# TensorE runs a step's background item ahead of the step's value groups, with a new table of places

**Profile.** The page is one execution under the profiler, slowest core; times in us unless marked ns, Lnnn a source line. Parts: engine busy times, 40 slices in busy tenths (PEclk is TensorE's granted clock), DMA queues, the critical chain, the costliest instruction groups (busy, mean ns, idle before and its releaser), DMA issues. The chain is left out here.

```text
span 7937.0 us, 169752 instructions
## 1 busy us (share of the span) xinstructions
PE 7134.3 (90%) x61039; PEld 2142.7 (27%) x61039; DVE 4791.9 (60%) x12112; ACT 6815.6 (86%) x5386; POOL 1192.0 (15%) x1165
## 2 busy tenths in 40 slices
PE   5557999999999999999999999999999999999987
PEld 2451222222222222222222222222222222222224
DVE  5985545554546666676766666666664454443653
ACT  2327999999999999999999999999999999999851
POOL 1751111111111121111111121111100000000000
PEclk8878999999999999999999999999999999999988
DMA  7754645454545455354545455454533233332338
GB/s 219 216 156 112 139 111 134 106 132 110 126 117 134 112 129 138 100 138 107 133 111 129 106 142 129 103 138 107 139 76 85 69 94 80 75 95 65 93 92 249
DMA packets 1512279, 961.55 MB, mean 121 GB/s; under 512 B 315721, under 2 KB 1415433, under 8 KB 1510802
## 3 DMA queue, kind: packets, MB, share of 16 engines
q1 hardware_dynamic: 1418562, 646.15, 33.6%
q0 software_dynamic: 92880, 304.42, 13.8%
HBM read 404.07 MB, written 76.38 MB: 61 GB/s over the span
## 5 line engine op out<-in xcount | busy, mean ns | idle before, releaser
L1155 ACT ACTIVATE e<-sc 128x1536 f32<-128x1536 f32 x4192 | 5728.2, 1545 | 361.5 <-PE sc L1057 236.7
L1089 PE MATMUL acc<-e,v_cur 128*9 128x512 f32 x25152 | 3344.3, 603 | 66.4 <-DVE acc_sb L992 66.0
L1057 PE MATMUL sc<-b_unit,a_cur 32*128 32x512 f16 x14592 | 1925.8, 388 | 368.6 <-ACT e L1155 263.9
L1057 PEld LDWEIGHTS sc<-b_unit,a_cur 32*128 32x128 f16 x14592 | 475.4, 91 | 3589.3 <-ACT e L1155 2621.8
L1051 DVE STREAM_TRANSPOSE e_turned<-e_turned 128x1024 f32<-128x1024 f32 x896 | 1066.2, 1223 | 146.0 <-DMA e_turned<-e_kept 116.1
L1155 ACT ACTIVATE e_kept<-sc 128x1536 f32<-128x1536 f32 x672 | 946.6, 1506 | 97.1 <-DMA e_turned<-e_kept 50.5
L628 POOL DMA_INDIRECT room<-table,idx_st x432 | 484.0, 1120 | 2303.2 <-ACT e L1155 1431.5
L628 POOL DMA_INDIRECT corners<-table,idx_st x441 | 421.6, 956 | 2030.9 <-ACT e L1155 1171.3
L1089 PE MATMUL acc<-e_kept,v_cur 128*9 128x512 f32 x4032 | 702.7, 598 | 0.0
L1089 PEld LDWEIGHTS acc<-e,v_cur 128*9 128x9 f32 x25152 | 407.0, 89 | 887.5 <-issue 789.5
L992 DVE COPY acc_sb<-acc 128x512 f32<-128x512 f32 x129 | 89.1, 691 | 732.9 <-PE acc L1089 732.2
(11 more groups left out here) (396 smaller groups left out, 5213.0 us busy)
## 6 DMA issues: line engine op xcount, KB each, us to landing
e_turned<-e_kept SPq DMA_DIRECT2D x3584, 128.0 KB
table<-pix SPq DMA_DIRECT2D x8, 2304.0 KB, 13.7
ew<-in_ew SPq DMA_DIRECT2D x12, 1024.0 KB, 7.8
ew<-in_ew SPq DMA_DIRECT2D x48, 256.0 KB, 6.6
x_ch<-in_x SPq DMA_DIRECT2D x4, 2048.0 KB, 8.9
qn<-q SPq DMA_DIRECT2D x64, 128.0 KB
ctx<-ctx_t SPq DMA_DIRECT2D x128, 64.0 KB, 1.8
out<-e_exp SPq DMA_DIRECT2D x32, 256.0 KB, 2.1
```

The costliest lines, as they stand in the source:

```text
L1057: last = self.nc.tensor.matmul(self.sc[k % self.SC][:, i, :], self.a[rows, t * P:(t + 1) * P], self.bst[u % 2][rows, :], start=True, stop= ...
L1089: last = self.nc.tensor.matmul(self.acc[32 * h:32 * h + self.E1, :], self.v[:, t, h, :], src, start=(i == 0), stop=(i == self.UNIT - 1))
L1155: self.nc.scalar.activation(out, self.sc[k % self.SC][:], ACT.Exp, scale=1.0 / HD ** 0.5).then_inc(self.exp_done, 1)
```

**Timings so far.**

- median of 3 runs: 7934.69 us
- the profiled execution: 7938.83 us
- its span in the profile: 7937.0 us
- granted TensorE clock, mean: 0.964
- TensorE matmuls busy: 7134.3 us, 90%
- ScalarE busy: 6815.6 us, 86%
- VectorE busy: 4791.9 us, 60%
- GpSimd busy: 1192.0 us, 15%
- exponentials (L1155, e and e_kept): 5728.2 + 946.6 us in 4864 instructions

**Computes.**

```python
x = x + _L0_conv_ref(_gn(x), ...)        # deformable 3 x 3 convolution
t = _to_tokens(x)                        # (4, 4096, 128)
...
    qkv = _qz_ring(heads + rx_theta)     # queries, keys and values are one tensor
    q = jnp.transpose(qkv, (0, 2, 1, 3)) # (4, 16, 4096, 8)
    scores = jnp.einsum('bhsd,bhtd->bhst', q, q) / np.sqrt(D)
    attn = jax.nn.softmax(scores, axis=-1)
    ctx = jnp.einsum('bhst,bhtd->bhsd', attn, q)
    attn_out = ctx @ w_comb.T + b_comb
    x1 = _ln(x + attn_out, g1, beta1)
    zf = jnp.cos(x1[..., :NQ_FFN]) * jnp.cos(ry_theta)
    h = jax.nn.relu(zf @ w1.T + b1)
    ffn_out = h @ w2.T + b2
    return _ln(x1 + ffn_out, g2, beta2)
```

**Change tried.** In `quad_pe` the number of value groups of a step is worked out first, as before. An item that needs no value group to be complete (first entry 0) then runs ahead of the groups; an item that does (the turning of a finished unit's context, entry above 0) stays behind them. All seven rows of `PLACES` are new; the order of the items is the same, their steps differ by 0 to 6. In "conv ffn" the last items, at 297, 299, 301, 303, 305, 306 and 307, go to 295, 297, 299, 301, 302, 304 and 305; items at 306 and above run after all groups, behind the last step. The first item goes to step 2 in all rows, from 2, 3 or 4.

```diff
--- before.py
+++ after.py
@@ -1126,10 +1126,13 @@
             needed = max(background[k][0] if k in background else 0, plan.before.get(k - 1, 0))
             closed = min((g for g, after in opens.items() if g and k <= after), default=total)
             assert needed <= min(ready, closed)
-            for _ in range(min(max(min(ready - done, at_once), ready - done - self.PV_BEHIND, needed - done), closed - done)):
+            count = min(max(min(ready - done, at_once), ready - done - self.PV_BEHIND, needed - done), closed - done)
+            if k in background and not background[k][0]:
+                background[k][1]()
+            for _ in range(count):
                 self.values(pe, done, qd)
                 done += 1
-            if k in background:
+            if k in background and background[k][0]:
                 background[k][1]()
         assert done == total
         for k in sorted(background):
@@ -1481,41 +1484,41 @@
               (QUADRUPLES - 1, QUADRUPLES, "last", ()))
     PLACES = {
         "conv first": (
-            2, 5, 6, 7, 9, 22, 24, 46, 53, 56, 58, 59, 60, 65, 67, 69, 70, 71, 73, 76, 84, 87, 89, 91,
-            93, 94, 97, 99, 103, 106, 107, 121, 128, 134, 158, 160, 162, 165, 167, 168, 171, 173, 175, 179, 180, 195, 205, 210,
-            233, 236, 238, 240, 242, 243, 246, 248, 250, 254, 255, 270, 296, 298,
+            2, 5, 6, 7, 9, 22, 24, 46, 52, 55, 57, 58, 59, 62, 64, 66, 67, 68, 69, 70, 84, 91, 93, 95,
+            97, 98, 101, 102, 106, 109, 110, 121, 128, 133, 158, 160, 162, 164, 166, 167, 170, 172, 174, 177, 178, 195, 204, 209,
+            233, 235, 237, 239, 241, 242, 245, 246, 249, 252, 253, 270, 294, 296,
...
         "conv": (
-            3, 5, 7, 9, 11, 12, 15, 17, 20, 24, 25, 46, 51, 56, 83, 87, 89, 91, 93, 94, 97, 99, 103, 106,
-            107, 121, 128, 134, 158, 160, 162, 165, 167, 168, 171, 173, 175, 179, 180, 195, 205, 210, 233, 236, 238, 240, 242, 243,
-            246, 248, 250, 254, 255, 270, 296, 298,
+            2, 4, 6, 8, 9, 10, 13, 14, 18, 21, 22, 46, 51, 56, 83, 86, 88, 89, 91, 92, 95, 97, 99, 102,
+            103, 121, 128, 133, 158, 160, 162, 164, 166, 167, 170, 172, 174, 177, 178, 195, 204, 209, 233, 235, 237, 239, 241, 242,
+            245, 246, 249, 252, 253, 270, 294, 296,
         ),
         "conv ffn": (
-            4, 11, 13, 15, 16, 17, 20, 27, 29, 31, 33, 35, 36, 46, 48, 51, 53, 55, 66, 73, 76, 78, 79, 85,
-            87, 95, 97, 99, 100, 103, 109, 111, 113, 115, 117, 118, 123, 125, 127, 129, 131, 142, 148, 151, 154, 155, 160, 162,
-            169, 171, 173, 174, 177, 184, 186, 188, 189, 192, 193, 197, 201, 204, 206, 208, 219, 226, 229, 231, 232, 235, 237, 244,
-            246, 248, 249, 252, 258, 260, 262, 263, 265, 267, 268, 272, 274, 297, 299, 301, 303, 305, 306, 307,
+            2, 9, 11, 13, 14, 15, 18, 26, 28, 30, 31, 33, 34, 46, 48, 51, 53, 54, 65, 72, 75, 77, 78, 85,
+            87, 94, 96, 98, 99, 101, 107, 109, 111, 113, 115, 116, 122, 124, 127, 129, 130, 141, 148, 151, 153, 154, 160, 162,
+            169, 171, 172, 173, 175, 183, 185, 187, 188, 191, 192, 197, 200, 203, 205, 206, 216, 223, 226, 228, 229, 234, 236, 243,
+            245, 247, 248, 250, 256, 257, 259, 261, 262, 263, 264, 271, 273, 295, 297, 299, 301, 302, 304, 305,
         ),
...
```

**After the run.** About level: a run takes 0.5% more time than it did.

| | before | after |
|---|---|---|
| median, on one chip, 8 runs each | 7936.84 us (7926.51 to 7942.55) | 7975.91 us (7962.66 to 7987.37) |
| ratio after / before | | 1.005, 95% interval 1.0039 to 1.0061 |
| span of the profiled execution | 7937.0 us | 7965.4 us |
| TensorE busy | 7134.3 us | 7163.8 us |
| ScalarE busy | 6815.6 us | 6809.4 us |

From the pages of the kernel before and of the kernel after (where L1155 has become L1158): line, engine, operation, count, then busy and mean ns, then the idle time in front and what ended most of it.

A forecast was written before the change was run, and what follows sets the result against it. The prediction took TensorE and ScalarE together as the bound. Gains of 11 to 19 us at the "conv ffn" ends and 5 us from other shifts made about 20 us, to 7915 us, range 7875 to 7950 us.

The forecast's parts named there:

- What bounds the kernel: Middle 1000 us: TensorE and ScalarE together, busy 945.6 and 933.5 us; gains only where one is starved.
- The end of a "conv ffn" quadruple: Loop's edge, eight quadruples: 2.4 us taken out, up to 1.0 us added, so 11 to 19 us won.
- up to 1.0 us: Step 304: the item now precedes groups for which ScalarE already waited 1.66 us, adding at most 1.0 us.
- All other shifts: Elsewhere in the table, including the first item put in step 2: 5 us won in all.
- The first item in step 2: Step 2, with no value group ready: the item fills a hole; counted within the 5 us of other shifts.
- The way to the slower side: Main stage: item in front delays groups and ring; 10.9 us per 1000 doubles, 7990 us (half: 7955); slower chance 0.21.

**Why the prediction was wrong.**

The prediction was 7915 us, 20 us faster; measured were 7975.91 against 7936.84 us, a ratio of 1.005 (1.0039 to 1.0061).

**The main cause** is value groups that run one step too late at the end of half of the quadruples, so that ScalarE has to wait for them. The main stage runs 16 quadruples of 304 steps; in each step TensorE makes scores, ScalarE takes their exponential, and TensorE runs a value group (products of earlier exponentials with the values, 1.05 us) or a background item. In the eight quadruples of the kind "conv ffn" the new table puts the last seven items into steps 295 to 305 instead of 297 to 307. A step with an item starts no value group unless more than two are behind or one is needed, so the groups fall two behind already at step 297 (before: at 301), and three times (steps 299, 302 and 303) instead of once (303) a group that must free the ring for ScalarE's exponential of step k runs only in TensorE's step k + 1. TensorE begins that step only after exponential k - 1; scores, item and group of it then pass while ScalarE stands, and behind it TensorE waits for ScalarE. ScalarE's waits at steps 299 to 303 rose from 1.7 to 10.7 us per quadruple. The eight quadruples lost 81.6 us by it and by shifts in their middle, and other quadruples gained. Two runs show that the late groups are what tips the sum into a slowdown, from two sides: with the seven items back at their old steps, all else as changed, the kernel took 7933.65 us (ratio 1.0001, 0.9992 to 1.0011); with every item left where the change put it, and four value groups per quadruple run one step sooner, just in time for their exponentials, it took 7934.54 us (0.9999, 0.9989 to 1.0009).

**What bounds the kernel** was right: TensorE and ScalarE are both near full (942.54 and 911.98 us busy in 1000 after), and the gain and the loss came from where one starves the other.

**The end of a "conv ffn" quadruple, predicted as a gain of 2.4 us less up to 1.0 us.** The gain was to come from items taken off the loop's edge, where ScalarE stands idle between two quadruples; the price was to be one item that now runs ahead of groups in step 304. This is the step that failed, in its price. The gain came: the idle time at the loop's edge shrank from 4.55 to 2.84 us at one end, and against the kernel with the last seven items put back the next quadruple's exponential 20 starts 3.0 us sooner on average. The price was mis-sized: the "up to 1.0 us" looked only at the item in step 304, where a wait of 1.66 us was known, in front of exponential 303. That wait rose from 1.7 to 4.1 us on average, and new waits of 3.3, 1.5 and 1.8 us came at steps 299, 301 and 302, because the items taken from the edge had to go into steps that had no room. The price was 8.9 us (10.7 with the new steps of the last seven items, 1.8 with the old), not 1.0; the quadruple took 452.4 us instead of 446.8. In all eight that is 44.6 us lost, where 11 to 19 were to be won. Taking work off an exposed place is only half of the sum: the other half is the place that receives it.

**All other shifts, predicted as a gain of 5 us.** In sum they gained 12.4 us (60.2 - 10.8 - 37.0), and that this lies near 5 is luck, since the parts are large and of opposite sign. Quadruples 0 and 12 to 15 gained 60.2 us (quadruple 12 alone went from 446.8 to 424.0 us, quadruple 0 from 476.6 to 459.3 us). Quadruples 1 to 3 lost 10.8 us. The eight "conv ffn" ones lost 81.6 us: 44.6 us go when the last seven items go back (3619.2 - 3574.6), and 37.0 stay. Which items make those, and which make the gains, was not tried; with the new table and the old order quadruple 0 and 12 to 15 gained too (463.8 and 1739.7 us, from 476.6 and 1778.6), so most of it is the table's. The first item in step 2 filled no hole that shows: with the last seven items back, exponential 20 of a quadruple starts 8.4 us beyond an even pace of 1.344 us, and 8.0 before. Seven kinds of quadruple were judged by one look at the end of one of them.

**The way to the slower side** that the prediction named was the new order: an item in front frees ScalarE's ring later, and waits for groups double, 70 us. The waits did double: from 94.8 to 202.1 us between 1000 and 7500 us of the trace. But the order didn't cost them. With the new order and the old table the kernel took 7937.97 us (ratio 1.0007, 0.9997 to 1.0016): waits for groups in quadruples 4 to 11 rose from 46.7 to 86.4 us, while waits for scores fell from 124.1 to 101.5, and the time stayed. With the new table and the old order it took 7999.55 us (ratio 1.0085, 1.0068 to 1.0102). So the table costs, and the order gives some of it back.

**The clock, a rival cause.** The granted TensorE clock fell to 0.50 at these same ends, behind a step with scores alone (294) and one with scores and a 0.39 us item (295). It looked like the cause. With that item one step later the clock stayed at 1.00 there in seven of eight quadruples, but 8.8 of the 10.7 us of waits stayed (7967.94 us, ratio 1.0039); with that item placed behind the light step in the kernel before, the clock fell in three of eight, for 3.4 us each, and the time was 7930.83 us (0.9997). With the four groups in time, ScalarE's waits at steps 299 to 303 were 1.8 us where the clock stayed up and 3.7 to 4.8 us where it fell; with the groups late they were 8.5 to 8.7 us where it stayed up behind step 295 and 9.3 to 12.9 us where it fell. So this fall adds 2 to 3 us per quadruple, and the late groups 6 to 7. Later falls, in steps 302 to 304, came only where a group ran late; what they add is inside the 6 to 7 us and was not told apart.

**What to carry to other kernels.**

Where two engines run in step with a ring between them, work out for each step how many steps ahead of its use a buffer is freed; a lead below zero makes them take turns, and four value groups per quadruple run one step sooner were worth 0.5% here. When work leaves an exposed place, price the steps that take it in the same sum, and do so for every kind of iteration, since gains of 60 us and losses of 92 us hid behind a difference of 32 us here, by the traces. A wait category that doubles is no loss until the other categories are read beside it.

**What the runs showed of the hardware.**

The clock can fall inside a stretch in which TensorE is busy for nearly all the time: in ten us of the kernel after it was busy for 9.55 us at a granted clock of 1.00, then came two steps with 0.95 us of idle time (0.45 of it already in those ten) and 0.64 us, and the next windows of 5 us have 0.74, 0.50 and 0.50. At 0.50, the lower of its two levels (1.2 against 2.4 GHz), three score tiles took 0.61 instead of 0.39 us, and a value group of eight records 1.90 instead of 1.04 us. Behind the same two light steps it fell in all eight quadruples of the changed kernel, in six of eight with the new table and the old order, in five of eight where four groups run a step sooner, and in three of eight in the kernel before with that item moved, so it isn't decided by those two steps alone. The Trainium skill, "TensorE: Matmul & The Clock Gate", section "Wait — 56ns, not 53.3ns?", gives 426.7 against 215.7 ns from start to start for matmuls of 512 columns at the two levels, a ratio of 1.98; the trace agrees in direction, with a smaller ratio, 1.90 / 1.04 = 1.83, for the records of a group.
